# A two-network graph kernel: no barrier between a dense phase and its edge phase, the carry in the bank of the values, queries and keys in quadrants, a rearranged preparation

### What is the reference?

```python
def exphormer_layer(h, edge_attr, src, dst, p):
    wq, wk, we, wv, wo, bo, g1, be1, w1, b1, w2, b2, g2, be2 = p
    Qh = (h @ wq).reshape(n, H, DH); Kh = (h @ wk).reshape(n, H, DH)
    Vh = (h @ wv).reshape(n, H, DH); Eh = (edge_attr @ we).reshape(-1, H, DH)
    s = jnp.sum(Kh[src] * Qh[dst] * Eh, axis=-1, keepdims=True) / np.sqrt(DH)
    score = jnp.exp(jnp.clip(s, -5.0, 5.0))
    wV = jax.ops.segment_sum(Vh[src] * score, dst, num_segments=n)
    Z = jax.ops.segment_sum(score, dst, num_segments=n)
    h_attn = (wV / (Z + 1e-06)).reshape(n, D)
    h1 = layer_norm(h + (h_attn @ wo + bo), g1, be1)
    ffn = jax.nn.relu(h1 @ w1 + b1) @ w2 + b2
    return layer_norm(h1 + ffn, g2, be2)

h = jnp.maximum(_layernorm(x, axis=-1), 0.0)
x = x + two_exphormer_layers(h)                      # H = 4
h = jnp.maximum(_layernorm(x, axis=-1), 0.0)
# third layer: qk = h @ qk_w.T + qk_b; v = h @ v_w.T + v_b; softmax over the edges of a destination
# of clip(qk[dst] . qk[src] / 8); out @ o_w.T + o_b; layer norm of (out + h)
x = x + third_layer(h)
```

### What does the change do?

- The barrier is kept after edge phases alone. Before an edge phase SyncE starts the first loads before the last puts, each load of `ends` waits for its own put, and TensorE waits for the few PSUM users of the dense phase that it would overwrite. The first three units of an edge phase are normed by VectorE (`FIRST = 3`), the others by GpSimd, as before.
- The carry (last sums, carry, whole sums) goes through bank 3, the bank of the values, and no longer waits for the variance's reader; the whole sums move from the head of VectorE's next step to the end of this one; TensorE turns the last sums before the variance and the carry after it.
- Queries and keys become four matmuls of 64x64 in the four quadrants instead of two of 128x128 with block-diagonal weights. Keys change their half, so the sources are gathered with neighbours swapped, and the value weights are put off the diagonal.
- The preparation: the first two loads of `x` go first, the small loads are split over SyncE's and ScalarE's queues, about six clearings leave VectorE (one goes to GpSimd), and the broadcast of `throughT` is issued in step 12 of the first dense phase instead of before it.

```diff
         def barrier(eng, ph):
-            eng.drain().then_inc(phase_end, 1)
-            eng.wait_ge(phase_end, 5 * (PHASES.index(ph) + 1))
+            if ph in EDGE:
+                eng.drain().then_inc(phase_end, 1)
+                eng.wait_ge(phase_end, 5 * (ph[1] + 1))
+        def dense_of(ph):
+            return ("dense", ph[1]), Unit(UNITS - 1)
+        def last_stored(ph):
+            d, size = ("dense", ph[1]), groups(("dense", ph[1]))
+            return [rows_stored.done(d, Unit(size - 1)), rows_stored.done(d, Unit(size - 2))]
...
         # sync
+            for k in range(2):
+                sp.dma_start(X[:, k, :, :], x[k * 2 * ROWS:(k + 1) * 2 * ROWS, :].rearrange("(p g) d -> p g d", g=2 * GP)
+                             ).then_inc(x_loaded.sems[k], 16)
             sp.wait_ge(ones_set, 1)
...
-                if ph[0] == "edge":
-                    for u in range(EUNITS - GSLOTS, EUNITS):
-                        slot, turns = gather_slot(l, u)
-                        sp.wait_ge(ends_out[slot], 16 * (turns + 1))
-                    read = x_centred if ph in RAW else rows_turned
-                    sp.wait_ge(read.sem, read.base[ph])
-                    start_early(ph, load_x if ph in RAW else load_n)
-                    if l < 2:
-                        start_early(ph, load_ea)
+            def ends_there(l, u):
+                slot, turns = gather_slot(l, u.n)
+                sp.wait_ge(ends_out[slot], 16 * (turns + 1))
+                if ph not in RAW:
+                    w(sp, rows_turned.done(*dense_of(ph)))
+                start_early(ph, load_x if ph in RAW else load_n)
+                if ph[1] < 2:
+                    start_early(ph, load_ea)
...
                     def puts(step):
+                        if ph == ("dense", 0) and step == 12:
+                            sp.wait_ge(runs_stored, 16)
+                            sp.dma_start(throughT[:, :], runs[0:1, :].to_broadcast([PW, EUNITS * 128])
+                                ).then_inc(runs_loaded, 16)
...
-                if k + 1 < len(PHASES):
-                    ahead(PHASES[k + 1])
+                    nxt = PHASES[k + 1]
+                    ahead(nxt)
+                    left = [u for u, at in enumerate(put_steps(ph[1])) if at > (PAIRS - 1 if ph in PAIRED else UNITS)]
+                    for i, u in enumerate(left):
+                        put(ph[1], u)
+                        if nxt in RAW and i + 2 < FIRST + 2:
+                            load_x(nxt, Unit(i + 2))
+                            early.append((load_x, i + 2))
...
-            sp.wait_ge(runs_stored, 16)
-            sp.dma_start(throughT[:, :], runs[0:1, :].to_broadcast([PW, EUNITS * 128])).then_inc(runs_loaded, 16)
...
         # gpsimd, edge step
                         for u in at(2):
-                            norm_x(ph, u)
+                            if u.n >= FIRST:
+                                norm_x(ph, u)
...
         # scalar, preparation
+            act.dma_start(prev_i[1:EP, :], grid[0:EP - 1, :, GP - 1]).then_inc(e_loaded, 16)
+            act.dma_start(next_i[0:EP - 1, :], grid[1:EP, :, 0]).then_inc(e_loaded, 16)
...
         # vector, preparation
-            dve.memset(X[:, :, :, :], 0.0)
-            chain(dve.drain())
-            for t in (EA, S, N0, X2, PAY):
-                dve.memset(t[:, :, :, :], 0.0)
-            for t in (first, carryT, *heads):
+            dve.memset(EA[:, :, :, :], 0.0)
+            for t in (first, *heads):
                 dve.memset(t[:, :], 0.0)
...
-            dve.tensor_copy(gidx[:, :, 0:GP], src_i[:, :].rearrange("p (u g) -> p u g", g=GP))
+            for s in range(2):
+                dve.tensor_copy(gidx[:, :, s:GP:2], by_unit(src_i)[:, :, 1 - s:GP:2])
...
         # vector, edge step
                     for u in at(-1):
-                        whole_sums(ph, u)
                         attention(ph, u)
...
+                    for u in at(0):
+                        products(u)
                     if ph in BACK:
                         for u in at(-3):
                             residual(ph, u)
-                    for u in at(0):
-                        products(u)
...
                     for u in at(0):
                         carry_of(u)
+                        whole_sums(ph, u)
+                    if ph in RAW:
+                        for u in at(2):
+                            if u.n < FIRST:
+                                norm_x(ph, u)
...
         # tensor, edge step
                     w(pe, sums_ready.done(ph, u))
-                    if u.n:
-                        w(pe, variance_logged.done(ph, Unit(u.n - 1)))
-                    pe.transpose(psA[0:D + hh, 0:128], S[:, u.slot, 0:D + hh, GP - 1], ident[:, :]
+                    pe.transpose(psV[0:D + hh, 0:128], S[:, u.slot, 0:D + hh, GP - 1], ident[:, :]
...
-                    pe.matmul(psQ, w_q[l][:, :], flat(HT[:, :, 1, :, :], u.slot), start=True, stop=True
-                        ).then_inc(queries_ready.sem, 1)
                     w(pe, sources_kept.done(ph, u))
-                    pe.matmul(psK, (w_k[l] if l < 2 else w_q[2])[:, :], flat(HT[:, :, 0, :, :], u.slot), start=True, stop=True
-                              ).then_inc(keys_ready.sem, 1)
+                    for r in range(2):
+                        p, c = slice(64 * r, 64 * r + 64), slice(64 - 64 * r, 128 - 64 * r)
+                        asked = pe.matmul(psQ[p, :], w_q[l][p, p], HT[p, u.slot, 1, :, :].rearrange("p j n -> p (j n)"),
+                                          start=True, stop=True)
+                        if r == 1:
+                            asked.then_inc(queries_ready.sem, 1)
+                        key = pe.matmul(psK[c, :], (w_k[l] if l < 2 else w_q[2])[p, p],
+                                        HT[p, u.slot, 0, :, :].rearrange("p j n -> p (j n)"), start=True, stop=True)
+                    key.then_inc(keys_ready.sem, 1)
...
-                    w(pe, messages_ready.before(ph, u, 1))
+                    w(pe, carry_spread.before(ph, u, 1))
...
+                    for u in at(0):
+                        last_sums(u)
                     for u in at(-1):
                         variance(ph, u)
+                    for u in at(0):
+                        carry(u)
                     for u in at(-2):
                         to_rows(ph, u)
-                    for u in at(0):
-                        last_sums(u)
-                        carry(u)
```

More of the change, by code:

```diff
@@ L35 @@
 EPS, ZEPS = 1e-5, 1e-6
+FIRST = 3
 LN_EXP_SET = 6
@@ L397, in _ @@
         def _(sp):
-            sp.wait_ge(ones_set, 1)
             def by_unit(t):
@@ L404, in columns @@
                 return t.rearrange("p (u g) -> p u g", g=GP)
-            sp.dma_start(columns(src_i[0:EP, :]), by_unit(src)).then_inc(e_loaded, 16)
[L407 to L410, removed]
@@ L411, in _ @@
-            sp.dma_start(next_i[EP - 1:EP, 0:EUNITS - 1], by_unit(dst)[0:1, 1:EUNITS, 0]).then_inc(e_loaded, 16)
-            def load(to, what):
-                sp.dma_start(to, what).then_inc(w_loaded, 16)
-            sp.wait_ge(ones_set, 2)
[L417 to L423, removed]
@@ L424, in _ @@
-            load(vec[:, names["fb0"]:names["fb0"] + 2], b1.rearrange("l p -> p l"))
+            for k in range(2):
+                sp.dma_start(X[:, k, :, :], x[k * 2 * ROWS:(k + 1) * 2 * ROWS, :].rearrange("(p g) d -> p g d", g=2 * GP)
+                             ).then_inc(x_loaded.sems[k], 16)
+            sp.wait_ge(ones_set, 1)
+            sp.dma_start(columns(dst_i[0:EP, :]), by_unit(dst)).then_inc(e_loaded, 16)
+            sp.dma_start(columns(src_i[0:EP, :]), by_unit(src)).then_inc(e_loaded, 16)
@@ L425, in _ @@
+            sp.wait_ge(ones_set, 2)
+            for name, v in vectors:
+                for q in range(2):
+                    sp.dma_start(col(name)[64 * q:64 * q + 64, :], v.rearrange("(p a) -> p a", a=1)).then_inc(w_loaded, 16)
             for k, m in enumerate((qk_w, v_w, o_w)):
                 for q in range(2):
-                    load(wtmp[:, k, 64 * q:64 * q + 64], m)
-            load(gain_row[:, :], ln2_g[1:2, :].to_broadcast([128, D]))
-            load(shift_row[:, :], ln2_b[1:2, :].to_broadcast([128, D]))
+                    sp.dma_start(wtmp[:, k, 64 * q:64 * q + 64], m).then_inc(w_loaded, 16)
@@ L431, in node_rows @@
+            sp.dma_start(gain_row[:, :], ln2_g[1:2, :].to_broadcast([128, D])).then_inc(w_loaded, 16)
+            sp.dma_start(shift_row[:, :], ln2_b[1:2, :].to_broadcast([128, D])).then_inc(w_loaded, 16)
             def node_rows(t, n, parts=slice(0, 128)):
@@ L466, in load_x @@
                 else:
+                    ends_there(ph[1], u)
                     sp.dma_start(X[:, h, :, :], ends[ph[1]][u.n, :, :, :]).then_inc(x_loaded.sems[h], 16)
@@ L480, in load_n @@
                 if ph[0] == "edge":
+                    ends_there(1, u)
```

(78 more changed lines are left out.)

### Where does the old version spend its time?

How to read it: one execution, slowest core, us unless ns; L and a number is a source line. 1 busy time by engine, 2 the same in 40 slices (tenths; PEclk the granted TensorE clock), 3 DMA queues, 4 the chain that set the end, 5 groups by cost and what they waited for, 6 DMA issues and landing times.

```text
span 3005.2 us, 33079 instructions
## 1 busy us (share of the span) xinstructions
PE 2378.5 (79%) x10005; PEld 1088.2 (36%) x10005; DVE 2328.9 (77%) x3281; ACT 1966.2 (65%) x3798; POOL 1962.5 (65%) x1869
## 2 busy tenths in 40 slices
PE   0899999958888859999997788884777775177773
PEld 0333333324444423333332444441333332044442
DVE  4888888858999638888886576773999997289993
ACT  0899999945666548888886455552788886145552
POOL 5677777604777767777772155555777777547776
PEclk9999999979999979999998899997999999588887
DMA  5344444321221026665564222220677776222210
GB/s 60 110 144 150 150 143 139 126 96 60 67 68 60 21 87 197 194 199 190 192 197 142 73 85 85 76 72 29 204 233 235 231 230 197 74 66 71 79 60 29
DMA packets 190186, 369.71 MB, mean 123 GB/s; under 512 B 60334, under 2 KB 66742, under 8 KB 189942
## 3 DMA queue, kind: packets, MB, share of 16 engines
q1 hardware_dynamic: 131994, 310.68, 30.7%
q0 software_dynamic: 58016, 56.92, 9.0%
HBM read 234.34 MB, written 135.80 MB: 123 GB/s over the span
## 4 chain that ended last, share of the span: by engine, by line
PE 50%; DVE 16%; POOL 13%; issue 9%; ACT 7%; DMA 3%; SPq 1%; POOLq 1%; DVEq 0%; ACTq 0%
POOL GB L651 13%; PE banks L1391 8%; PE banks L1383 8%; PE banks L1402 7%; PE banks L1398 6%; PE banks L1410 4%; PE banks L1356 3%; PE banks L1346 3%; PE banks L1324 3%; PE banks L1506 2%; PE banks L1372 2%; PE banks L1374 1%; DVE S L1238 1%; DVE NT L1073 1%; DVE T L1129 1%
## 5 line engine op out<-in xcount | busy, mean ns | idle before, releaser
L651 POOL DMA_INDIRECT GB<-in_x_dram,gidx x400 | 424.0, 1060 | 155.1 <-issue 141.1
L651 POOL DMA_INDIRECT GB<-normed,gidx x400 | 395.3, 988 | 130.9 <-issue 121.7
L651 POOL DMA_INDIRECT GB<-x,gidx x400 | 378.7, 947 | 130.8 <-issue 121.6
L1383 PE MATMUL banks<-SQ,mean 128*128 128x512 f32 x738 | 415.1, 644 | 6.3 <-ACT SQ L725 3.5
L660 POOL DMA_INDIRECT x<-OUT,sidx x200 | 214.1, 1070 | 277.3 <-DVE OUT L1113 222.0
L737 ACT ACTIVATE HID<-banks,vec 128x512 f32<-128x512 f32 x492 | 309.4, 680 | 69.7 <-PE banks L1391 63.1
L1073 DVE SCALAR_TENSOR_TENSOR NT<-banks,vec,R 128x512 f32<-128x512 f32 x369 | 274.8, 745 | 68.2 <-ACT R L732 68.1
L1324 PE MATMUL banks<-ident,N 128*128 128x128 f32 x992 | 148.1, 285 | 222.9 <-POOL N L678 102.7
L1391 PE MATMUL banks<-NT,w 64*128 64x512 f32 x984 | 281.4, 647 | 38.6 <-DVE N L1096 38.1
L713 ACT ACTIVATE SQ<-XM 128x1024 f32<-128x1024 f32 (+1 forms) x197 | 166.9, 847 | 204.2 <-DVE XM L1038 202.0
L725 ACT ACTIVATE SQ<-banks,vec 128x512 f32<-128x512 f32 x369 | 241.2, 685 | 85.7 <-PE banks L1374 54.6
(11 more groups left out here) (155 smaller groups left out, 4779.6 us busy)
## 6 DMA issues: line engine op xcount, KB each, us to landing
X<-x SPq DMA_DIRECT2D x194, 256.0 KB
X<-in_x_dram SPq DMA_DIRECT2D x96, 512.0 KB
ends<-GB SPq DMA_DIRECT2D x75, 512.0 KB, 4.7
X<-ends SPq DMA_DIRECT2D x50, 512.0 KB
out_dram<-OUT SPq DMA_DIRECT2D x97, 256.0 KB
normed<-N SPq DMA_DIRECT2D x48, 512.0 KB
N<-normed SPq DMA_DIRECT2D x48, 512.0 KB
x<-OUT SPq DMA_DIRECT2D x48, 512.0 KB
```

The source lines that it names most:

```text
L651: pool.indirect_dma_start(out=GB[:, slot, g, :], out_offset=None, in_=table[l][:, :], in_offset=bass.IndirectOffsetOnAxis(ap=gidx[:, u, g: ...
L1383: pe.matmul(in_variance(ph, u), mean[:, :], SQ1[:, u.slot, :], start=True, stop=True).then_inc(variance_ready.sem, 1)
```

### How long did it take before?

| what | before |
|---|---|
| time, median of 3 runs (lowest to highest) | 3003.6 us (3002.55 to 3004.01) |
| profiled execution: its time, its span | 3007.01 us, 3005.2 us |
| busy share of the span: PE, DVE, ACT, POOL | 79%, 77%, 65%, 65% |
| mean granted TensorE clock | 0.935 of full speed |
| step of the edge phase of layer 0, 1, 2 (distance of the same instruction in neighbouring units) | 15.28, 15.81, about 13.6 us |
| instructions | 33,079 |

### Did it help?

The kernel now needs 3.5% less time.

The changed kernel takes 2899.9 us (median, 2897.52 to 2901.14), the kernel before 3003.8 us beside it: ratio 0.965, 95% interval 0.9636 to 0.9665. It is faster by about 104 us. The profiled execution has a span of 2899.3 us, where before it was 3005.2. The forecast was 2840 us with a range of 2800 to 2885: the direction was right, the size was not.

A forecast was written before the change was run, and what follows sets the result against it. The prediction took DVE as the limit of the edge steps, with GpSimd and DVE nearly full in layer 2. Its terms, 22 + 33 + 50 + 60, gave 165 us of gain, leaving 2840 us, range 2800 to 2885.

The forecast's parts named there:

- the start: Start of the kernel: two transfers, 18.05 and 17.26 us, leave the path; 22 us of the 35 taken as gain.
- the borders of layers 0 and 1: Dense to edge phase: waits of 12.01 and 14.41 us go, with drain and refill 16 and 17 us gained.
- the border of layer 2: Four engines idle while GpSimd ends its gathers, about 2540 to 2603 us; most of that goes, 50 us.
- the edge steps: Edge phases: whole sums leave the chain and quadrants relieve PE; 25 times 2.4 is 60 us gained.
- Layer 1: Edge steps of layer 1: 1.3 us gained per step, as DVE has more room there.
- Layer 0: Edge steps of layer 0: DVE limits at 14.05 us of 15.28; 0.9 of the 1.2 us gained per step.
- Layer 2: Edge steps of layer 2: 0.2 us gained per step, as GpSimd and DVE are nearly full.
- The quadrants: Edge steps: quadrants relieve PE, busy 22.33 of 25 us, after which DVE limits; no separate size given.
- The way to a slower kernel: Edge steps: DVE waits for the carry's round trip, 1.8 us net in 75 steps, about 3035 us; slower 0.03.

### Why was the prediction wrong in size and right in direction?

The forecast was a gain of 165 us as the sum of four terms: 22 at the start, 33 at the borders of layers 0 and 1, 50 at the border of layer 2, 60 in the edge steps. The gain measured is 104 us. Its main causes are two: with the carry alone put back as it was (bank, place on TensorE, place of the whole sums), the profiled span was 35.0 us longer (2934.3 for 2899.3 us), and with the barrier put back after every phase, and the loads between the last puts of layer 2 taken out with it, 38.8 us longer (2938.1 us). The rest of the 105.9 us of span is the start, 10.5 us, a step of layer 1 that stays 0.59 us shorter with the carry put back, about 15 us over 25 steps, and some 7 us that no run separates. Of the 59 us that the forecast had too much, 33 lie at the borders of layers 0 and 1, 11.5 at the start and 10 at the border of layer 2.

**The borders of layers 0 and 1, 33 us forecast, none measured: this step failed.** The forecast let the drain, the wait for the first load and the refill go away with the barrier: it took that wait for a consequence of the barrier. Both kernels issue that load behind the last store of the dense phase; VectorE then stands 12.65 us before and 12.69 us after the change. With a barrier after every phase again, the edge phases of layers 0 and 1 began within 1.5 us of the changed kernel's time. With the first loads of these two edge phases issued three steps before the end of the dense phase, and nothing else altered, the kernel took 2874.95 us, ratio 0.9561 to the kernel before, and the span fell by 25.6 us: what the border cost was the issue order of SyncE, and the change left that as it was. The order of issue could have been read from the timeline of SyncE before the change, where the loads stand 0.49 us behind the last store.

**The start, 22 us forecast, 10.5 measured: mis-sized.** The forecast took two transfers, the round trip of `runs` and the first loads of `x`, out of the path. They did leave it, and the first centring matmul came 18.8 us earlier, near the forecast: VectorE began on `x` 6.3 us earlier (50.84 for 57.09 us), and its wait of 12.49 us for the second load was gone. But the broadcast that had stood there was not removed, it was moved to step 12 of the dense phase, and there the next load of `x` was issued behind it: the load took 19.92 us, and VectorE waited 6.54 us for it. VectorE ended the phase only 10.5 us ahead. Cut into 17 small transfers, one per step, the broadcast caused no wait, and the phase ended another 6.9 us earlier.

**The border of layer 2, 50 us forecast: the mechanism was right.** GpSimd's first scatter comes 26.4 us after its last gather, where it was 72.7 us: 46.3 us. Of these 4.6 us go to slower gathers (504.0 us for 499.4), which now run beside the edge phase's work and are back at 499.1 us with the barrier put back, and 1.8 us to the scatters, so that the layer as a whole gives 39.9 us. What was not taken has a name too: of the last four puts the first three each have one load of `ends` behind them, and each put waits for gathers. With four such loads issued behind the first of these puts and ahead of the other three, and one more unit normed by VectorE, the first scatter came 14.5 us after the last gather and the span fell by 8.8 us.

**The edge steps, 60 us forecast.** As a sum this is near, and by luck: 25 steps of 0.25 and 2.05 us are about 58 us. The terms were not near.

- Layer 1 gave 2.05 us per step, 1.3 forecast. Here the chain runs variance, logarithm, exponential, squares, squares' sum, then VectorE up to the normed input of the network, then TensorE up to the variance again. The whole sums stood in it with 1.43 us; at the end of the step before, they run while ScalarE takes logarithm, exponential and squares. Putting the carry back gave 1.46 us of it back. The other 0.59 us remained with the carry put back (15.22 for 15.81 us). Before the change the chain of this layer ran through the three residual operations and then the two products; the change puts the products ahead of the residual, and they are no longer in it. That this is the cause is argued from the chains and was not run alone.
- Layer 0 gave 0.25 us, 0.9 forecast: this term failed. There the chain runs through VectorE's own work from the messages to the network input, and a term that is only moved from the head of one step to the end of the step before, on the same engine, stays in it. The forecast took VectorE's busy time, 14.05 us per step, for a bound that the step would come near once TensorE was relieved. But VectorE was nearly full in the kernel before too: its busy time per step went from 14.00 to 13.81 us (means over 15 steps), and its waits of over 0.1 us from 1.04 to 1.00 us, so that the whole gain of 0.25 us is in these two. The waits that stay are those for the turned carry, for the scores and for ScalarE's exponentials:

```profile
824.41 0.72 DVE L1152 TENSOR_TENSOR CS<-banks,head 128x544 f32<-128x544 f32 x1 [0.37 <-PE banks L1513]
...
833.35 0.19 DVE L1248 TENSOR_SCALAR SC<-banks 128x32 f32<-128x32 f32 x1 [0.31 <-PE banks L1547]
833.86 1.11 DVE L1255 TENSOR_TENSOR PAY<-banks,PAY 128x512 f32<-128x512 f32 x1 [0.32 <-ACT PAY L853]
```

- Layer 2 gave nothing (13.67 to 13.80 us), 0.2 forecast. After the change GpSimd sets it: in its scatters and norms it waited 0.8 us in all for another engine. Before, it waited 9.2 us of 322, so it was near that limit already, though the chain that ended last ran through VectorE and TensorE. From the first scatter to the last the phase took 321.9 us before and 323.7 after, and between 321.7 and 324.0 us in all six variants that were run: with quadrants or without, with the carry in either place, with barriers or without.

**The quadrants**, which the forecast counted as relief for TensorE, gave nothing measurable: with two full matmuls instead, for queries and for keys, the kernel took 2902.94 us, ratio 0.9657 (0.9641 to 0.9673) where the changed kernel has 0.965 (0.9636 to 0.9665), at the same steps of layers 0 and 1. The four small matmuls do run side by side. From the timeline of the changed kernel in layer 0:

```profile
824.75 0.64 PE L1522 MATMUL banks<-HT,w_q 64*64 64x512 f32 x1
...
824.75 0.64 PE L1526 MATMUL banks<-HT,w_k 64*64 64x512 f32 x1
```

The Trainium skill says of such tiles in "TensorEngine Tiling (Array Packing)", section "Key Properties": different tiles can load weights and multiply in parallel. This trace agrees, with both records starting at 824.75 us. But in the steady steps of layers 0 and 1 no chain passes through queries and keys, in the kernel before neither, so their time is not the kernel's. In layer 2 the chain does pass through them in some steps, in both kernels. In the kernel before (L1483 is the queries, L1486 the keys):

```profile
2703.53 0.91 PE banks L1483 x2
2704.45 1.48 PE banks L1486 x2
```

There the quadrants gave nothing either: with the full matmuls the step of layer 2 was 13.71 us, where the changed kernel has 13.80.

**The way to a slower kernel**, a wait of VectorE at the end of each step for the round trip of the carry over TensorE, is there but small: 0.37 us in each step of layer 0, 0.9 us in layer 2, and in layer 1 0.56 and 0.45 us, where VectorE stood 2.51 us for the turned last sums before. Before:

```profile
1844.20 0.47 DVE L1248 TENSOR_TENSOR_SCAN carryT<-throughT,carryT,banks 68x125 f32<-68x125 f32 x1 [2.51 <-PE banks L1472]
```

After:

```profile
1859.44 0.47 DVE L1276 TENSOR_TENSOR_SCAN carryT<-throughT,carryT,banks 68x125 f32<-68x125 f32 x1 [0.56 <-PE banks L1508]
1860.36 0.72 DVE L1152 TENSOR_TENSOR CS<-banks,head 128x544 f32<-128x544 f32 x1 [0.45 <-PE banks L1513]
```

### What carries over to other kernels?

Before a barrier is priced, look at what the first engine behind it waits for and where that is issued: if the issue stands behind the last store, in program order of one queue, the barrier can be free and the order the cost, as at two of the three borders here. A transfer that is moved off the start is not gone: here it made the next load of its queue late by 6.54 us, and cut into 17 pieces it made none late. Moving work to another step of the same engine gained only where that engine waited for another one; ask of each phase what its chain passes through, since the same edit was worth 1.46 us per step in one phase, 0.25 in another, and nothing where GpSimd set the pace.

### What did the runs show of the hardware?

The scan over `S` (128x544, in layer 2 128x520) takes 1.29 us in layer 1, and 2.57 to 2.58 us in nearly every step of layers 0 and 2 in which GpSimd norms a unit at that time. From the timeline of the changed kernel, GpSimd's norm and VectorE's scan in layer 0:

```profile
819.50 1.90 POOL L688 TENSOR_TENSOR N<-XM,st 128x1024 f32<-128x1024 f32 x1 [1.78 <-ACT st L744]
...
819.96 2.58 DVE L1266 TENSOR_TENSOR_SCAN S<-FL,PAY 128x544 f32<-128x544 f32 x1
```

and the same scan in layer 1, where GpSimd norms nothing, and in the last step of layer 0, where it has nothing left to norm:

```profile
1678.73 1.29 DVE L1266 TENSOR_TENSOR_SCAN S<-FL,PAY 128x544 f32<-128x544 f32 x1
...
1014.00 1.29 DVE L1266 TENSOR_TENSOR_SCAN S<-FL,PAY 128x544 f32<-128x544 f32 x1
```

The scan starts 0.46 us after the norm and is longer by 1.29 us; the norm ends 1.44 us after the scan's start. So it looks as if the scan did little until GpSimd was done. The Trainium skill, "SBUF — State Buffer", section "Who interferes with whom", states that a VectorE instruction with two inputs in SBUF contends with a GpSimd instruction that reads SBUF, that the port pair which the two share is an exclusive lock, and that issue order decides who blocks. In these steps, where the norm comes first, the trace agrees within 0.15 us. In one step of layer 2 it differs:

```profile
2770.36 3.73 DVE L1266 TENSOR_TENSOR_SCAN S<-FL,PAY 128x520 f32<-128x520 f32 x1
...
2771.05 1.93 POOL L688 TENSOR_TENSOR N<-XM,st 128x1024 f32<-128x1024 f32 x1
```

Here the scan began 0.69 us before the norm, and still it was the scan that became longer, from 1.24 us (its time in the last steps of layer 2) to 3.73 us, while the norm kept its length. In all these steps the scan ended 1.1 to 1.2 us after the norm did, so by these records it is the scan that waits, whichever began first. No run here moved the norm off GpSimd in the steady steps, so what the chain of layer 0 would gain by it is open.

TensorE's granted clock in the last edge phase was 0.80 after the change (2600 to 2750 us) and 0.87 before (2700 to 2850 us), as a mean between its two levels, with 109.3 us of matmuls in the stretch after and 112.9 before. In the steps after the change TensorE stands 3.3 to 4.6 us, waiting for VectorE's scan; the variance matmul behind this wait takes 1.71 us in the chain, with a granted clock of 0.50 (2622 to 2624 us), the lower level (1.2 GHz), where the same one takes 0.87 us in layer 1, whose stretches have a granted clock of 1.00 (2.4 GHz). It cost no time that these runs show: from 2620 to 2770 us the granted clock was 0.78 in the changed kernel at a step of 13.80 us, 0.75 with the carry put back at 13.65 us, and 0.85 with the two full matmuls at 13.71 us.
